# Slab statistics counted on VectorE and spread in one trip, in a spiking recurrent block

## The edit

From slab 8 on, VectorE counts the mean and variance of 512 values four times in each partition (`bn_stats`) and joins the four (`bn_aggr`). One pair of DMAs per slab writes the 128 x 2 results to DRAM and reads them back spread over all partitions. ScalarE makes the slab's mean and variance of them in four short instructions (`whole_slab`): the mean of the means, the mean of the variances, and the spread of the means. The two long ScalarE passes over each slab and the trips for pairs go away; GpSimd makes the scales of one slab in each step instead of those of two in every second step.

```diff
@@ -75,10 +75,11 @@
         var_eps = sb("var_eps", [P, 2])
         rstd = sb("rstd", [P, 2])
         shift = sb("shift", [P, 2])
-        sums_all = sb("sums_all", [P, P, 2])
-        squares_all = sb("squares_all", [P, P, 2])
-        sums_dram = nc.dram_tensor("sums_dram", [P, 2], f32).ap()
-        squares_dram = nc.dram_tensor("squares_dram", [P, 2], f32).ap()
+        parts = [sb(f"parts{i}", [P, 2]) for i in range(2)]
+        parts_all = [sb(f"parts_all{i}", [P, P, 2]) for i in range(2)]
+        parts_dram = [nc.dram_tensor(f"parts_dram{i}", [P, 2], f32).ap() for i in range(2)]
+        within = sb("within", [P, 1])
+        between = sb("between", [P, 1])
         raw_w_lif, raw_w_rec = state[3], state[2]
 
 
@@ -120,10 +121,10 @@
         rstd_ready = sem("rstd_ready")
         shift_ready = sem("shift_ready")
         squares_ready = sem("squares_ready")
-        sums_out = sem("sums_out")
-        sums_spread = sem("sums_spread")
-        squares_out = sem("squares_out")
-        squares_spread = sem("squares_spread")
+        parts_ready = sem("parts_ready")
+        parts_out = sem("parts_out")
+        parts_spread = sem("parts_spread")
+        within_ready = sem("within_ready")
         xn_ready = sem("xn_ready")
         chunk_transposed = sem("chunk_transposed")
         hi_ready = sem("hi_ready")
@@ -146,7 +147,7 @@
         LOOPS = (S - AHEAD_BLK - 1 - LOOP_FIRST) // SLOTS
         LOOP_END = LOOPS * SLOTS
         LAST_Q = S - LOOP_END
-        SINGLE = 6
+        COUNTED = 8
 
         def has(b, q, d):
 
@@ -156,13 +157,9 @@
 
             return isinstance(b, int) and b + q in steps
 
-        def spreads_pair(b, q):
-
-            return q % 2 == 0 and has(b, q, 2) and (not isinstance(b, int) or b + q >= SINGLE)
-
-        def totals_pair(b, q):
-
-            return q % 2 == 1 and has(b, q, 4) and (not isinstance(b, int) or b + q >= SINGLE - 1)
+        def counted(b, q):
+
+            return has(b, q, 0) and (not isinstance(b, int) or b + q >= COUNTED)
 
         def chunk_ps(q, c):
 
@@ -203,30 +200,24 @@
                 sp.wait_ge(out_ready, (b + q + 1) * TPP)
                 sp.dma_start(out_nat[b + q], nat_ring[q % SLOTS][:]).then_inc(out_stored[q % SLOTS], 16)
 
-            def spread_sums(b, q):
-
-                n = 8 * (b + q - SINGLE)
-                sp.wait_ge(sum_ready, b + q + 1)
-                sp.dma_start(sums_dram, sums[:]).then_inc(sums_out, 16)
-                sp.wait_ge(sums_out, n)
-                sp.dma_start(sums_all[:], sums_dram.partition_broadcast(P)).then_inc(sums_spread, 16)
-
-            def spread_squares(b, q):
-
-                n = 8 * (b + q - SINGLE)
-                sp.wait_ge(squares_ready, b + q + 1)
-                sp.dma_start(squares_dram, squares[:]).then_inc(squares_out, 16)
-                sp.wait_ge(squares_out, n)
-                sp.dma_start(squares_all[:], squares_dram.partition_broadcast(P)).then_inc(squares_spread, 16)
+            def parts_to_dram(b, q):
+
+                sp.wait_ge(parts_ready, b + q - COUNTED + 1)
+                sp.dma_start(parts_dram[q % 2], parts[q % 2][:]).then_inc(parts_out, 16)
+
+            def spread_parts(b, q):
+
+                sp.wait_ge(parts_out, 16 * (b + q - COUNTED + 1))
+                sp.dma_start(parts_all[q % 2][:], parts_dram[q % 2].partition_broadcast(P)).then_inc(parts_spread, 16)
 
             def step(b, q):
-                if totals_pair(b, q):
-                    spread_sums(b, q + 3)
-                if spreads_pair(b, q):
-                    spread_squares(b, q + 2)
+                if counted(b, q + 3):
+                    parts_to_dram(b, q + 3)
                 if has(b, q, AHEAD_NAT):
                     sp.wait_ge(out_stored[(q + AHEAD_NAT) % SLOTS], dma_count(b, q + AHEAD_NAT - SLOTS))
                     load_nat(b, q + AHEAD_NAT)
+                if counted(b, q + 3):
+                    spread_parts(b, q + 3)
                 if has(b, q, AHEAD_BLK + 1):
                     replace_blk(b, q + AHEAD_BLK + 1)
                 store(b, q - 1)
@@ -300,8 +291,10 @@
                 nc.gpsimd.tensor_tensor(rows, rows, b_rec_bc[:], ALU.add).then_inc(residual_ready, 1)
 
             def step(b, q):
-                if spreads_pair(b, q) or is_step(b, q, 4):
+                if is_step(b, q, 4):
                     scales(b, q + 2)
+                if counted(b, q + 2):
+                    scales(b, q + 2, 1)
                 if has(b, q, 1):
                     for j in range(TPP):
                         add_bias(b, q + 1, j)
@@ -359,13 +352,9 @@
                 nc.scalar.activation(xT[q][:, 0, c, :], chunk_ps(q, c), ACT.Copy).then_inc(hi_ready, 1)
 
             def total(b, q):
-                if is_step(b, q, 1, 2, 3, 4, 5, 6, 7):
-                    act.wait_ge(blk_loaded[q % SLOTS], blk_count(b, q))
-                    if b + q > 1:
-                        act.wait_ge(sum_ready if b + q == 7 else squares_ready, b + q - 1)
-                else:
-                    act.wait_ge(blk_loaded[q % SLOTS], blk_count(b, q))
-                    act.wait_ge(sum_ready if q % 2 else squares_ready, b + q - 1)
+                act.wait_ge(blk_loaded[q % SLOTS], blk_count(b, q))
+                if b + q > 1:
+                    act.wait_ge(sum_ready if b + q == 7 else squares_ready, b + q - 1)
                 nc.scalar.activation(unused[:], blk_ring[q % SLOTS][:].rearrange("p m f -> p (m f)"), ACT.Copy,
                                      accum_out=sums[:, q % 2:q % 2 + 1]).then_inc(sum_ready, 1)
 
@@ -379,18 +368,19 @@
                 nc.scalar.activation(var_eps[:, q % 2:q % 2 + n], stat_ps[:, 2 + q % 2:2 + q % 2 + n], ACT.Copy,
                                      bias=EPS).then_inc(var_eps_ready, n)
 
-            def means_of_pair(b, q):
-
-                act.wait_ge(sums_spread, 8 * (b + q - SINGLE))
-                for i in range(2):
-                    nc.scalar.activation(unused_stat[:, i, :], sums_all[:, :, i], ACT.Copy, scale=-1.0 / (R * D),
-                                         accum_out=neg_mean[:, i:i + 1]).then_inc(neg_mean_ready, 1)
-
-            def variances_of_pair(b, q):
-                act.wait_ge(squares_spread, 8 * (b + q - SINGLE))
-                for i in range(2):
-                    nc.scalar.activation(unused_stat[:, 2 + i, :], squares_all[:, :, i], ACT.Copy, scale=1.0 / (R * D), bias=EPS / P,
-                                         accum_out=var_eps[:, i:i + 1]).then_inc(var_eps_ready, 1)
+            def whole_slab(b, q):
+
+                col = slice(q % 2, q % 2 + 1)
+                act.wait_ge(parts_spread, 16 * (b + q - COUNTED + 1))
+                nc.scalar.activation(unused_stat[:, 0, :], parts_all[q % 2][:, :, 0], ACT.Copy, scale=-1.0 / P,
+                                     accum_out=neg_mean[:, col]).then_inc(neg_mean_ready, 1)
+                nc.scalar.activation(unused_stat[:, 1, :], parts_all[q % 2][:, :, 1], ACT.Copy, scale=1.0 / P, bias=EPS / P,
+                                     accum_out=within[:]).then_inc(within_ready, 1)
+                act.wait_ge(neg_mean_ready, b + q + 1)
+                nc.scalar.activation(unused_stat[:, 2, :], parts_all[q % 2][:, :, 0], ACT.Square, bias=neg_mean[:, col],
+                                     accum_out=between[:]).then_inc(within_ready, 1)
+                act.wait_ge(within_ready, 2 * (b + q - COUNTED + 1))
+                nc.scalar.activation(var_eps[:, col], between[:], ACT.Identity, bias=within[:], scale=1.0 / P).then_inc(var_eps_ready, 1)
 
             def deviations(b, q, n=2):
 
@@ -402,8 +392,8 @@
                                      bias=neg_mean[:, q % 2:q % 2 + 1],
                                      accum_out=squares[:, q % 2:q % 2 + 1]).then_inc(squares_ready, 1)
 
-            def normalise(b, q, n=2):
-                act.wait_ge(shift_ready, b + q + 1 if n == 1 else b + q - q % 2 + 2)
+            def normalise(b, q):
+                act.wait_ge(shift_ready, b + q + 1)
                 slot = blk_ring[q % SLOTS]
                 nc.scalar.activation(slot[:], slot[:], ACT.Identity, bias=shift[:, q % 2:q % 2 + 1],
                                      scale=rstd[:, q % 2:q % 2 + 1]).then_inc(xn_ready, 2)
@@ -457,18 +447,12 @@
                 hi_part(b, q, 2)
 
             def step(b, q):
-                if totals_pair(b, q):
-                    totals(b, q + 3)
-                if spreads_pair(b, q):
-                    means_of_pair(b, q + 2)
-                    deviations(b, q + 2)
-                    deviations(b, q + 3)
+                if counted(b, q + 2):
+                    whole_slab(b, q + 2)
                 if has(b, q, 1):
                     hi_parts(b, q + 1)
                 if has(b, q, 2):
                     halves(b, q - 2)
-                if spreads_pair(b, q):
-                    variances_of_pair(b, q + 2)
                 if has(b, q, 2):
                     normalise(b, q + 2)
 
```

(31 more changed lines are left out.)

## The computation

```python
def _gn(v, G=4, eps=1e-5):                 # v is x, G groups of its axis 1
    g = v.reshape(B_, G, C_ // G, H_, W_)
    m = jnp.mean(g, axis=(2, 3, 4), keepdims=True)
    s = jnp.var(g, axis=(2, 3, 4), keepdims=True)
    return ((g - m) / jnp.sqrt(s + eps)).reshape(v.shape)

inp = jnp.einsum('tbnd,de->tbne', xn, W_lif) + b_lif      # xn = _gn(x)
def step(mem, i_t):
    mem = mem + (i_t - mem) / 2.0
    sp = _spike(mem - 1.0)                 # forward value: 1 where mem > 1
    mem = mem * (1.0 - sp)
    return (mem, sp)
_, sp_seq = jax.lax.scan(step, tr_mx, inp)
g = xn * (1.0 - sp_seq)
out = x + jnp.einsum('tbnd,dp->tbnp', g, W_rec) + b_rec
```

## The kernel as it stood

| What | Value |
|---|---|
| time, median of 3 (lowest to highest) | 2826.6 us (2826.57 to 2827.53) |
| the profiled execution's own time | 2824.73 us |
| span of its trace | 2822.5 us |
| TensorE matmuls busy | 2804.8 us (99%) |
| VectorE busy | 2283.3 us (81%) |
| ScalarE busy | 1445.8 us (51%) |
| GpSimd busy | 899.0 us (32%) |
| chain that ended last | TensorE 97%, VectorE 1%, SyncE's DMA queue 1% |
| DMA | 425.48 MB, mean 151 GB/s |

### Profiler output for the unedited kernel

The page is one execution under the profiler, slowest core; times in us unless marked ns, Lnnn a source line. Parts: engine busy times, 40 slices in busy tenths (PEclk is TensorE's granted clock), DMA queues, the critical chain, the costliest instruction groups (busy, mean ns, idle before and its releaser), DMA issues.

```text
span 2822.5 us, 37520 instructions
## 1 busy us (share of the span) xinstructions
PE 2804.8 (99%) x12356; PEld 2316.3 (82%) x12356; DVE 2283.3 (81%) x2331; ACT 1445.8 (51%) x1915; POOL 899.0 (32%) x661
## 2 busy tenths in 40 slices
PE   8999999999999999999999999999999999999999
PEld 6788888888888888888888888888888888888887
DVE  7888788888887888888878888888888887888885
ACT  5655554555455545554555455545554555555541
POOL 3423233133232331332323323323233232332331
PEclk9999999999999999999999999999999999999999
DMA  9666666765677667666666666666766666567641
GB/s 223 183 151 159 156 139 150 156 159 139 153 150 160 141 142 163 152 146 142 159 155 147 140 159 153 152 140 157 152 154 139 159 151 154 139 153 158 155 125 60
DMA packets 450475, 425.48 MB, mean 151 GB/s; under 512 B 32528, under 2 KB 318224, under 8 KB 450448
## 3 DMA queue, kind: packets, MB, share of 16 engines
q1 hardware_dynamic: 449872, 425.12, 66.2%
q10 hardware_dynamic: 576, 0.00, 0.0%
HBM read 290.72 MB, written 134.34 MB: 151 GB/s over the span
## 4 chain that ended last, share of the span: by engine, by line
PE 97%; SPq 1%; DVE 1%; DMA 0%; issue 0%; ACT 0%; POOL 0%; DVEq 0%; ACTq 0%; POOLq 0%
PE r_ps L843 16%; PE r_ps L844 16%; PE r_ps L845 16%; PE y_ps L785 16%; PE y_ps L787 16%; PE y_ps L786 16%; SPq L186 0%; DMA nat_ring<-in_x_dram 0%; SPq L236 0%; DVE xT_ps L585 0%; DVE xT L609 0%; POOL nat_ring L300 0%; SPq L242 0%; DVE state L638 0%; ACT xT L354 0%
## 5 line engine op out<-in xcount | busy, mean ns | idle before, releaser
L300 POOL TENSOR_TENSOR nat_ring<-nat_ring,b_rec_bc 128x512 f32<-128x512 f32 x512 | 830.2, 1657 | 21.2 <-DMA nat_ring<-in_x_dram 21.2
L785 PE MATMUL y_ps<-xT,wl 128*128 128x512 f32 x2048 | 798.3, 390 | 0.5 <-DVE state L638 0.5
L787 PE MATMUL y_ps<-xT,wl 128*128 128x512 f32 x2048 | 797.5, 389 | 0.0
L786 PE MATMUL y_ps<-xT,wl 128*128 128x512 f32 x2048 | 797.5, 389 | 0.0
L843 PE MATMUL r_ps<-wr,gated 128*128 128x512 f32 x2040 | 793.9, 389 | 1.6 <-DVE nat_ring L653 1.6
L845 PE MATMUL r_ps<-wr,gated 128*128 128x512 f32 x2040 | 793.6, 389 | 0.0
L844 PE MATMUL r_ps<-wr,gated 128*128 128x512 f32 x2040 | 793.6, 389 | 0.0
L354 ACT ACTIVATE xT<-xT_ps 128x1024 fp32r<-128x1024 f32 x252 | 259.3, 1029 | 924.4 <-DVE xT_ps L585 924.4
L640 DVE SCALAR_TENSOR_TENSOR gated<-state,xT 128x1024 fp32r<-128x1024 f32 x512 | 662.7, 1294 | 17.6
L291 POOL TENSOR_TENSOR rstd<-var_eps,minus_half 128x2 f32<-128x2 f32 (+1 forms) x67 | 47.0, 701 | 1827.4 <-ACT unused_stat L392 1768.8
L638 DVE TENSOR_TENSOR state<-y_ps,state 128x512 f32<-128x512 f32 x512 | 349.2, 682 | 319.1 <-PE y_ps L787 319.1
(11 more groups left out here) (61 smaller groups left out, 1044.2 us busy)
## 6 DMA issues: line engine op xcount, KB each, us to landing
nat_ring<-in_x_dram SPq DMA_DIRECT2D x128, 1024.0 KB, 8.7
out_dram<-nat_ring SPq DMA_DIRECT2D x128, 1024.0 KB, 4.4
blk_ring<-in_x_dram SPq DMA_DIRECT2D x508, 256.0 KB, 5.9
sums_all<-sums_dram SPq DMA_DIRECT2D x60, 128.0 KB, 5.2
squares_all<-squares_dram SPq DMA_DIRECT2D x60, 128.0 KB, 5.5
nat_ring<-in_L_conv_tr_mx_dram SPq DMA_DIRECT2D x16, 256.0 KB, 9.6
blk_ring<-in_x_dram SPq DMA_DIRECT2D x8, 128.0 KB, 3.5
state<-in_L_conv_W_lif_dram SPq DMA_DIRECT2D x4, 256.0 KB, 5.8
```

The lines of the kernel that those rows point to most:

```text
L300: nc.gpsimd.tensor_tensor(rows, rows, b_rec_bc[:], ALU.add).then_inc(residual_ready, 1)
L785: nc.tensor.matmul(y_ps[e % 2][:], wl[:, 1, k, cols], hi[:, k, :], start=k == 0, stop=False)
L786: nc.tensor.matmul(y_ps[e % 2][:], wl[:, 0, k, cols], lo[:, k, :], start=False, stop=False)
L787: return nc.tensor.matmul(y_ps[e % 2][:], wl[:, 0, k, cols], hi[:, k, :], start=False, stop=k == C - 1)
```

## A guess before measuring

TensorE was taken to bound the kernel; 3.3 to 3.6 us added to VectorE against 3.1 us of room would cost 24 to 60 us over 120 slabs, the lower half likelier. Forecast 2852 us, range 2825 to 2885.

## Measured

New time over old: 1.0028, so close to no change.

The changed kernel takes 2834.1 us (median of 10 runs, 2832.2 to 2835.6), the kernel before 2826.1 us (median of 10): a ratio of 1.0028, 95% interval 1.0019 to 1.0037. It is 8.0 us slower.

The account below looks back on a forecast made before the run.

Parts of the forecast that it names:

- The kernel before is bound by TensorE, and ScalarE's lost passes give nothing: TensorE's matmuls fill all 353.00 us of the steady stretch; taking two passes of about 2 us a slab off ScalarE gains nothing.
- Four counts and an aggregate take 2.7 to 3.0 us of VectorE a slab: On VectorE: 4 x 0.685 + 0.263 = 3.0 us a slab, perhaps 2.7 where successive instructions overlap a little.
- GpSimd's adds meet the first reset in each slab instead of every second, 0.57 us more: VectorE's first reset overlaps GpSimd's bias adds every slab, taking up to 2.365 instead of 1.217 us: 0.57 us more a slab.
- VectorE's waits for TensorE, 3.1 us a slab, are the room for all this: VectorE's idle time ended by TensorE's products, 41.0 + 9.7 us over 16.25 slabs, can take about 3.1 us of work a slab.
- VectorE's own cycle is the sum of its instructions, and what exceeds the room is lost: VectorE's additions of 3.3 to 3.6 us against 3.1 make its cycle 0.2 to 0.5 us longer than TensorE's; TensorE waits.
- The rival: VectorE stays inside 21.7 us a slab and two PSUM banks hide its lateness: 2826 us; chance of the same time 0.39.

## Afterwards

### Why the prediction was wrong in size

**Main cause.** The changed kernel is 8.0 us slower because each slab takes 21.84 us where TensorE alone needs 21.76. VectorE, which now counts, has no waits for TensorE left in the steady stretch, and in every slab its first reset waits for an add of GpSimd that is under way (1.89 us instead of 1.22). Both are needed, the counts and the adds: with the adds cut to 2 of 512 columns and all counts in it the kernel took 2825.2 us, and with the counts alone put on the kernel before, whose adds come for two slabs at a time, 2825.7 us. With counts and adds as in the change, but the fourth count moved ahead of the first reset, it took 2825.1 us. All three are like the kernel before at 2826.0.

**What sets 21.84 us.** Instructions of VectorE with two inputs in SBUF (the core's working memory; PSUM is the one that takes TensorE's products), the reset and the gated input, make no headway beside an add of GpSimd: they wait until it is done, and the next add waits for them (2.27 us instead of 1.29). The stretch of the first reset over its 1.22 us follows what is left of the add when the reset starts:

| Kernel | add left, us | reset longer by, us |
|---|---|---|
| a fifth count ahead of the reset | 0.17 | 0.07 |
| the change | 0.76 | 0.67 |
| scales made later | 1.20 | 1.09 |

What is left is worked out from the 1.25 us from an add's start to the next add's (1401.33 to 1402.58 in the changed kernel) and the two starts. In all three the reset ends 1.11 to 1.13 us after the add does, whenever it started. The Trainium skill, GPSIMD Engine Reference, Specifications, says that GpSimd shares its SBUF interfaces with VectorE and contends with, among others, its instructions that have two SBUF inputs. The traces agree on which are hit (resets 1540 ns on average where one by itself takes 1217; counts with one input stay at 681 ns and outputs with one of two inputs in PSUM at 675 ns). The table shows that the price here is the rest of an add, not a slower rate.

So the slab is a loop through three engines: from the second reset through ScalarE's halves, normalising and statistics and GpSimd's scales to the adds 7.34 us, the first add 1.25 us, and from its end through the first reset, the second spike, the transposes and low parts on VectorE to the next second reset 1415.83 - 1402.58 = 13.25 us: 21.84 together. Each run changed the leg that it should. One more count put into the last leg lengthened that leg alone, to 13.85 us, and cost its time in full (2906.9 us, 0.60 us a slab). The same kind of count ahead of the first reset lies beside the loop: the legs stay 7.34, 1.25 and 13.24 us, the reset waits less, and the run took 2836.6 us, 2.5 us more in all and none of it in the slab's pace. With the scales made later the first leg alone grew, by 0.43 us to 7.77, and the slab by 0.42 us (2886.1 us). Moving the fourth count ahead of the first reset takes its 0.97 us out of the last leg, far more than the 0.08 us by which the loop exceeds TensorE's pace; TensorE then sets the time again (2825.1 us).

**Point by point.**

- *The kernel before is bound by TensorE, and ScalarE's lost passes give nothing.* Right: ScalarE's busy time fell by 410 us, and none of it came back as time.
- *Four counts and an aggregate take 2.7 to 3.0 us of VectorE a slab.* Right: by starts, 1.19 us for the first two, 0.60, 0.97 and 0.17, 2.93 together. 0.36 of it is no counting: it is what the wait for the fourth count adds, which the prediction didn't name. The run without that wait, 2825.1 us, also moved the count, so what the wait alone is worth is not shown.
- *GpSimd's adds meet the first reset in each slab instead of every second, 0.57 us more.* The event was right: the first reset took 1.89 us in every slab. The size came near for a wrong reason. Mean resets grew from 1.50 to 1.54 us and gated inputs from 1.29 to 1.38, 2 x 0.04 + 4 x 0.09 = 0.44 us a slab. The resets hardly cost more than before, since each waits 0.67 us where every second one waited 1.15; the gated inputs do.
- *VectorE's waits for TensorE, 3.1 us a slab, are the room for all this.* This is the term of the sum that was mis-sized: 2.93 + 0.44 = 3.37 us went in and the slab grew by 0.08, so there was room for 3.3. A likely reason, read from the timeline and tested by no run: an instruction that another follows at once gives it its last 0.08 us (an output of 0.67 us, the next started 0.59 us later), one that a wait follows does not, and two or three waits a slab went away. 0.2 us is much in a sum whose result was 0.2 to 0.5 us: 25 us were forecast and 8 came.
- *VectorE's own cycle is the sum of its instructions, and what exceeds the room is lost.* This step was wrong in kind, and it is the one that failed: a further count of 0.61 us lengthened the slab by 0.00 or 0.60 us (2836.6 or 2906.9 us) by where it stood against the adds. The sum closes above only with stretches read from the changed kernel's own trace; to forecast them one needs to know which instructions meet an add, and how late in it.
- *The rival: no slowdown, if overlaps save 0.5 us or the adds land beside the resets' slot.* It nearly came: 0.2 us more room was there, and 0.08 us a slab were missing for the same time. What decided was where the adds fell against the resets, which the prediction didn't work out.

### What to carry to other kernels

When the engine with the spare time comes near the pace of the bottleneck, stop adding up durations and draw the loop of waits that returns once per tile; ask of each instruction that you add in which leg of it it lies. A wait for the result of the instruction just ahead is part of the price, 0.36 us here, so look for other work to put between. Where GpSimd's elementwise work meets VectorE instructions with two SBUF inputs, look at how much of the GpSimd instruction is left at each meeting: here that rest was paid every time.

### What the runs showed of the hardware

- A reset of VectorE (two inputs in SBUF) and GpSimd's bias adds take turns by whole instructions: the reset took 1.29 to 2.31 us instead of 1.22, by how much of an add was left when it started, and the add behind it 2.27 us instead of 1.29.
- A count (0.68 us) followed at once by another instruction kept VectorE 0.60 us; followed by a wait for its own result, 0.97 us.
- GpSimd's scale of one column took 1.15 us beside a gated input in the changed kernel, and 0.55 us where a count and an output ran beside it.
